# First FFN product: float32 on two row halves of the TensorE array in place of two float32r products

**Trace summary.** The page is one execution under the profiler, slowest core; times in us unless marked ns, Lnnn a source line. Parts: engine busy times, 40 slices in busy tenths (PEclk is TensorE's granted clock), DMA queues, the critical chain, the costliest instruction groups (busy, mean ns, idle before and its releaser), DMA issues.

```text
span 216.2 us, 4299 instructions
## 1 busy us (share of the span) xinstructions
PE 208.2 (96%) x1453; PEld 170.0 (79%) x1453; DVE 132.5 (61%) x468; ACT 122.2 (57%) x208; POOL 4.5 (2%) x27
## 2 busy tenths in 40 slices
PE   7999999989899999999999999999999999999990
PEld 3899999964469879779779689689699599576750
DVE  1454433435364768868868868858958732877642
ACT  2454334336674386495595594594682896386420
POOL 2000000012200000000000000000000000000000
PEclk9999999999999999999999999999999999999999
DMA  6463530000000000000000000000000000023335
GB/s 151 90 155 66 122 64 0 0 0 0 3 3 0 0 3 0 5 0 0 0 0 0 0 0 0 0 0 0 0 0 0 3 2 0 0 77 113 99 112 171
DMA packets 14868, 6.69 MB, mean 31 GB/s; under 512 B 7912, under 2 KB 14792, under 8 KB 14856
## 3 DMA queue, kind: packets, MB, share of 16 engines
q1 hardware_dynamic: 14568, 6.27, 11.1%
q10 hardware_dynamic: 288, 0.27, 0.4%
HBM read 3.48 MB, written 3.06 MB: 30 GB/s over the span
## 4 chain that ended last, share of the span: by engine, by line
PE 95%; DVE 1%; issue 1%; ACT 1%; DVEq 0%; ACTq 0%
PE bank L493 30%; PE bank L363 15%; PE bank L476 8%; PE bank L477 7%; PE bank L478 7%; PE bank L525 5%; PE bank L316 4%; PE bank L573 3%; PE bank L512 3%; PE bank L513 3%; PE bank L439 2%; PE bank L448 2%; PE bank L333 1%; PE bank L338 1%; PE bank L456 1%
## 5 line engine op out<-in xcount | busy, mean ns | idle before, releaser
L493 PE MATMUL bank<-z,e 128*128 128x129 f32 (+1 forms) x576 | 69.3, 276 | 0.0
L493 PEld LDWEIGHTS bank<-z,e 128*128 128x128 f32 (+1 forms) x576 | 67.3, 190 | 0.9
L676 ACT ACTIVATE e<-bank,shift_c 128x746 f32<-128x746 f32 x48 | 42.3, 882 | 25.4 <-PE bank L478 23.9
L477 PE MATMUL bank<-zt_lo,zt_hi 128*128 128x373 f16 x96 | 30.8, 321 | 0.1
L478 PE MATMUL bank<-zt_hi,zt_lo 128*128 128x373 f16 x96 | 30.8, 321 | 0.0
L476 PE MATMUL bank<-zt_hi 128*128 128x373 f16 x94 | 30.4, 324 | 0.2
L722 ACT ACTIVATE g<-bank,fc_bias 128x374 f32<-128x374 f32 x32 | 15.7, 574 | 11.0 <-PE bank L513 11.0
L637 ACT ACTIVATE y<-bank,bias_c 128x373 f32 (+1 forms) x16 | 9.1, 572 | 20.0 <-PE bank L363 20.0
L795 DVE BATCH_NORM_STATS2 bn<-y (+1 forms) x16 | 8.8, 548 | 17.9 <-ACT y L637 17.9
L690 ACT ACTIVATE n<-h,ln_off,ln_rstd 128x128 f32<-128x128 f32 x48 | 19.3, 487 | 0.0
L929 DVE TENSOR_SCALAR z<-h,ln_mean,ln_rstd 128x128 f32<-128x128 f32 x42 | 11.4, 343 | 10.4 <-ACT h L668 10.4
(11 more groups left out here) (137 smaller groups left out, 295.0 us busy)
## 6 DMA issues: line engine op xcount, KB each, us to landing
out<-r SPq DMA_DIRECT2D x8, 256.0 KB
xin<-in_x SPq DMA_DIRECT2D x8, 160.0 KB
out<-r SPq DMA_DIRECT2D x8, 117.0 KB
xin<-in_x SPq DMA_DIRECT2D x8, 74.4 KB
xin<-in_x SPq DMA_DIRECT2D x16, 32.0 KB
fc_rows<-in_L_ffn_fc_w SPq DMA_DIRECT2D x1, 256.0 KB, 3.2
xin<-in_x SPq DMA_DIRECT2D x8, 29.2 KB
wpad<-in_L_tok_W ACTq DMA_DIRECT2D x1, 200.0 KB, 3.3
```

Source lines behind the costliest of these rows:

```text
L477: nc.tensor.matmul(dst, zt_hi[:, at:at + P], zt_lo[:, cols], start=False, stop=False)
L493: last = nc.tensor.matmul(o_ps[:, par, j * (C + 1):(j + 1) * (C + 1)], e[0:rows, k, tile_cols(i):tile_cols(i) + P], z[zu][0:rows, k, :], s ...
L676: nc.scalar.activation(e[:, i, 0:T].rearrange("p (a n) -> p a n", a=2), s_ps[:, i % 2, :, 0:NP], ACT.Exp, bias=shift_c[:, :]).then_inc(e_o ...
```

**Starting point.**

- time, median of 3: 218.06 us (217.8 to 218.76)
- the profiled execution: time / span: 219.49 us / 216.2 us
- TensorE busy: 208.2 us (96% of the span), 1453 instructions
- weight loads busy: 170.0 us (79%)
- VectorE busy: 132.5 us (61%)
- ScalarE busy: 122.2 us (57%)
- GpSimd busy: 4.5 us (2%)
- chain that ended last: TensorE 95%, VectorE 1%, ScalarE 1%, issue 1%
- lines 512 and 513 (the first FFN product): 3% of that chain each
- granted TensorE clock: 0.998

**Task.**

```python
h = tok(x)
h = h + attn(layernorm(h))
h = h + ffn(layernorm(h))

def ffn(x, fc1_w, fc1_b, fc2_w, fc2_b):
    ll, lh, hl, hh = haar_dwt2(x)          # ll = (a + b + c + d) * 0.5, half the rows and channels
    ll_up = interp_linear_last(ll, c)      # 64 -> 128 channels
    h = gelu(einsum('bfc,hc->bfh', ll_up, fc1_w) + fc1_b)     # 512 hidden
    ll_new = einsum('bfh,oh->bfo', h, fc2_w) + fc2_b          # 64
    return haar_idwt2(ll_new, lh, hl, hh)
```

**Change tried.** The folded weights are stored once, in float32 and doubled (`scale=2.0`), as 128 rows that hold the same 64 rows twice; the band is stored twice at a quarter of the sum (`ll_two`), in float32 and without the split into a rounded half and the rest. Each chunk of `hidden` is now one float32 product over 64 rows, even chunks on the upper and odd chunks on the lower row half of the array, in place of two float32r products over 128 rows. GELU and the reuse of the four PSUM banks wait for two chunks at a time. One ScalarE copy and GpSimd's subtraction for the weights go, with the wait for it. Two hunks that only declare semaphores are left out.

```diff
@@ -80,8 +80,7 @@
         w_hi = sb("w_hi", [P, 2, SPAN + 1, C], F32R)
         w_lo = sb("w_lo", [P, 2, SPAN + 1, C], F32R)
         fc1_t = sb("fc1_t", [C, HID])
-        fc1_hi = sb("fc1_hi", [P, HID], F32R)
-        fc1_lo = sb("fc1_lo", [P, HID], F32R)
+        fc1_fold = sb("fc1_fold", [P, HID])
         fc2_t = sb("fc2_t", [P, KC, CH])
 
         xin = [sb(f"xin{u}", [P, NB, XW]) for u in range(2)]
@@ -121,13 +120,12 @@
         ln_off = sb("ln_off", [P, NT])
         q = sb("q", [P, NB, C])
         ll2 = sb("ll2", [P, NB, CH])
-        ll_hl = sb("ll_hl", [P, NB, 2, CH], F32R)
-        ll_t = sb("ll_t", [P, B, NPE], F32R)
+        ll_two = sb("ll_two", [P, NB, 2, CH])
+        ll_t = sb("ll_t", [P, B, NPE])
         r = sb("r", [P, B, NB, 2, C])
 
         g = [sb(f"g{u}", [P, KC, NPE]) for u in range(2)]
         u_sb = [sb(f"u_sb{u}", [P, NB * P]) for u in range(2)]
-        fc1_raw = g[0][:, 1:3, :].rearrange("p k n -> p (k n)")[:, 0:HID]
 
 
         bank03 = ps("bank03", [P, 4, 512])
@@ -300,11 +297,6 @@
 
             pool.wait_ge(ln0_step, 4)
             pool.tensor_tensor(ln_rstd[:, NT:], ln_var[:, NT:], minus_half[:, :], ALU.pow).then_inc(rstd0_ok, 1)
-
-            pool.wait_ge(folded_ok, 1)
-            pool.wait_ge(zt_lo_ok, 1)
-            pool.tensor_tensor(fc1_lo[:, :], fc1_raw, fc1_hi[:, :].bitcast(FP32), ALU.subtract)\
-                .then_inc(fold_ok, 1)
 
 
         @block.tensor
@@ -450,11 +442,11 @@
                 last.then_inc(z_tr, 1)
 
             def transpose_ll(b, dst):
-                pe.wait_ge(ll_lo_ok, b + 1)
+                pe.wait_ge(ll_two_ok, b + 1)
                 for j in range(NB):
                     rows = min(P, NPE - P * j)
                     last = nc.tensor.transpose(dst[:, P * j:P * j + rows],
-                                               ll_hl[0:rows, j, :, :].rearrange("p a c -> p (a c)").bitcast(FP32),
+                                               ll_two[0:rows, j, :, :].rearrange("p a c -> p (a c)"),
                                                ident[0:rows, 0:rows])
                 last.then_inc(ll_tr, 1)
 
@@ -507,11 +499,10 @@
                     if isinstance(b, int) and b == 0:
                         pe.wait_ge(e_ok, B * NT)
                     else:
-                        pe.wait_ge(g_ok, KC * b - (KC - 1) + k)
-                    rhs = ll_t[:, b, :]
-                    nc.tensor.matmul(f_ps[:, k, 0:NPE], fc1_hi[:, P * k:P * k + P], rhs, start=True, stop=False)
-                    nc.tensor.matmul(f_ps[:, k, 0:NPE], fc1_lo[:, P * k:P * k + P], rhs, start=False, stop=True)\
-                      .then_inc(f_mm, 1)
+                        pe.wait_ge(g_ok, KC * b - (KC - 1) + (k | 1))
+                    rows = slice(CH * (k % 2), CH * (k % 2) + CH)
+                    nc.tensor.matmul(f_ps[:, k, 0:NPE], fc1_fold[rows, P * k:P * k + P], ll_t[rows, b, :],
+                                     start=True, stop=True).then_inc(f_mm, 1)
 
             def project(b, u):
 
@@ -539,7 +530,6 @@
                 attend(b, u, 0)
                 attend(b, u, 1)
                 if last:
-                    pe.wait_ge(fold_ok, 1)
                     hidden(0)
                 attend(b, u, 2)
                 if last:
@@ -718,7 +708,7 @@
                 if b >= 2:
                     act.wait_ge(u_mm, b - 1)
                 for k in range(KC):
-                    act.wait_ge(f_mm, KC * b + k + 1)
+                    act.wait_ge(f_mm, KC * b + (k | 1) + 1)
                     nc.scalar.activation(g[u][:, k, :], f_ps[:, k, 0:NPE], ACT.Gelu,
                                          bias=fc1_bias[:, k:k + 1]).then_inc(g_ok, 1)
 
@@ -728,8 +718,7 @@
                 nc.scalar.activation(h_ch[:, 0:NB * P], y[:, 0:NB * P], ACT.Identity,
                                      bias=bn_shift[:, :], scale=bn_scale[:, :]).then_inc(h_ch_ok, 1)
                 act.wait_ge(fold_mm, 1)
-                nc.scalar.activation(fc1_hi[:, :], fold_ps, ACT.Copy)
-                nc.scalar.activation(fc1_raw, fold_ps, ACT.Copy).then_inc(folded_ok, 1)
+                nc.scalar.activation(fc1_fold[:, :], fold_ps, ACT.Copy, scale=2.0).then_inc(folded_ok, 1)
                 for par in range(2):
                     if par == 0:
                         act.wait_ge(st_even_ok, 1)
@@ -914,11 +903,8 @@
                 nc.vector.tensor_tensor(ll2[:, :, :], qv[:, :, :, 0], qv[:, :, :, 1], ALU.add).then_inc(ll2_ok, 1)
                 dve.wait_ge(ll2_ok, b + 1)
                 dve.wait_ge(ll_tr, b + 1)
-                nc.vector.tensor_scalar(ll_hl[:, :, 0, :], ll2[:, :, :], 0.5, None, ALU.mult).then_inc(ll_hi_ok, 1)
-                dve.wait_ge(ll_hi_ok, b + 1)
-                nc.vector.scalar_tensor_tensor(ll_hl[:, :, 1, :], ll2[:, :, :], 0.5,
-                                               ll_hl[:, :, 0, :].bitcast(FP32), ALU.mult, ALU.subtract)\
-                  .then_inc(ll_lo_ok, 1)
+                nc.vector.tensor_scalar(ll_two[:, :, :, :], ll2[:, :, :].unsqueeze(2).broadcast_to((P, NB, 2, CH)),
+                                        0.25, None, ALU.mult).then_inc(ll_two_ok, 1)
 
             def first_norm(b, u):
 
@@ -1015,7 +1001,7 @@
                 else:
                     dve.wait_ge(ll_t_ok, b + 2)
                 nc.vector.scalar_tensor_tensor(u_sb[u][:, 0:NPE], u_ps[:, u, 0:NPE], fc2_bias[:, :],
-                                               ll_t[:, b, :].bitcast(FP32), ALU.add, ALU.subtract)\
+                                               ll_t[:, b, :], ALU.add, ALU.subtract)\
                   .then_inc(u_ok, 1)
 
             def finish(b, u):
```

More of the change, by code:

```diff
@@ L180, in tower_kernel @@
         folded_ok = sem("folded_ok")
-        fold_ok = sem("fold_ok")
         h_ch_ok = sem("h_ch_ok")
@@ L200, in tower_kernel @@
         rden_ok, h2_ok, n_ok = sem("rden_ok"), sem("h2_ok"), sem("n_ok")
-        q_ok, ll2_ok, ll_hi_ok, ll_lo_ok = sem("q_ok"), sem("ll2_ok"), sem("ll_hi_ok"), sem("ll_lo_ok")
+        q_ok, ll2_ok, ll_two_ok = sem("q_ok"), sem("ll2_ok"), sem("ll_two_ok")
         r_ok = sem("r_ok")
```

**After the run.** Change in run time: +0.42%.

The kernel takes 218.92 us (median of 20 runs) after the change, against 218.09 us (median of 20 runs) before: a ratio of 1.0042, with a 95% interval of 1.0027 to 1.0058, so 0.6 to 1.3 us slower; the two medians alone give 1.0038. One of the 20 runs after took 738.74 us and is left out of the ratio as slow, and nothing on record says why it was. The profiled executions have the same span, 216.2 us. That agreement is chance: other executions on record span 215.4 to 216.1 us before and 216.3 to 217.2 us after without it, and in the profile of after the first stage, where the change touches only the copies of the folded weights, ended 1.02 us earlier. So the two are compared from the start of attention on.

The account below looks back on a forecast made before the run. The prediction took TensorE alone to bound the kernel; 0.3 us for the first products in eight batches plus about 0.2 us for each of two returns to the whole array gave +0.7 us, so 218.8 us, range 217.4 to 222.5.

Parts of the forecast that it names:

- TensorE alone bounds the kernel there: Attention loop and tail: TensorE busy 19.95 us of 20 and 10.00 of 10, so other engines' lost work buys nothing.
- the row halves run side by side: First FFN product: if both row halves overlap, eight float32 records take 1.27 us, plus the cost of changing the array split.
- The estimate of 0.316 us for one float32 record: First FFN product: one float32 record of 374 columns, estimated from transposes of 128 columns at 0.108 us each.
- The strongest rival: First FFN product: row halves don't overlap, eight records take 2.53 us, 1.16 more per batch, about 227.3 us; no separate chance.
- The 1.41 us for the product, taken over from the column halves: First FFN product: 1.41 us as in the second product, against 1.37 before; 0.04 more in eight batches, 0.3 us.
- going back to the whole array costs about 0.2 us: Attention products behind two of the first FFN products: return to the whole array may cost about 0.2 us each time.
- the coarser GELU wait costs nothing: GELU behind the first FFN product: half a microsecond of delay fits in before the next first product, so no cost.
- the forecast rise of 0.7 us: Whole kernel: the summed terms make it 0.7 us slower, to 218.8 us.

**Why the prediction was right, and where its terms were off.**

The prediction was 218.8 us, 0.7 us above before; measured were 218.92 us and a ratio of 1.0042 (1.0027 to 1.0058).

The main cause: each first FFN product now changes how the TensorE array is split (whole, row halves or column halves), and each change that could be isolated cost 0.15 to 0.20 us of TensorE time, while TensorE is the engine that sets the end. Without that price the new product would be the faster one. Issued a second time right behind themselves, the eight float32 records on the two row halves took 1.26 us, less than the 1.37 us of the eight float32r records before the change; behind full-array work they took 1.46 us. The price showed with all four products on one row half too (2.71 us against 2.52 us over the whole array), where nothing runs side by side and a median record lasts as long as over the whole array (474 and 477 ns). The way back costs the same again: the attention products behind the first two of these products took 1.54 and 2.88 us after the change, and 1.34 and 2.68 us both before it and with the product over the whole array.

Most batches already had two such changes: into the column halves of the second product, and back out for the spreading product (0.87 us for six records, against 0.65 us for six transposes between full-array work). The change makes it three: whole array to row halves, row halves to column halves, column halves to whole array. The two old ones cost what they did: 1.41 us for the second product and 0.87 us for the spreading product, before and after. So a batch gains 0.11 us by the faster records and loses 0.20 us by the one change that is new.

The Trainium skill states on its page TensorEngine Tiling (Array Packing), section Key Properties, that changing the tiling mode, unlike changing the tile, drains the engine. The traces agree, with 0.15 to 0.20 us at each change whose cost could be isolated, and with none between the upper and the lower row half, whose eight records take half of the whole array's time.

Point by point:

- That TensorE alone bounds the kernel there, so that what the other engines lose buys nothing, held. TensorE stays busy 19.93 us of 20 in the loop and 10.00 of 10 in the tail. A ScalarE copy at the start went away, and from the copy of the turned first weights to the start of attention it still took 10.51 us (45.80 to 56.31), against 10.50 before (46.83 to 57.33).
- That the row halves run side by side, as the column halves do, held: 1.26 us for eight records against 2.52 us over the whole array. The estimate of 0.316 us for one float32 record held with it (2.52 us for eight). The strongest rival was that they don't, with 2.53 us per batch and 227.3 us in all; that is about what the kernel does when the same product is given the whole array: 2.52 us and 226.31 us.
- The 1.41 us for the product, taken over from the column halves, was the term that was too small. It measured 1.46 us, so about 0.09 us more than before in seven batches and not 0.04 in eight: 0.6 us, where 0.3 was expected.
- That going back to the whole array costs about 0.2 us behind each of the two products that stand in the attention held: 0.20 and 0.20 us. A third such place was overlooked, the last turn of the low band behind the seventh product (0.47 us against 0.32).
- Overlooked on the other side: the third product follows a second product directly, and before the change it paid for the way out of the column halves itself (1.56 us). It became 0.10 us shorter.
- That the coarser GELU wait costs nothing held. With waits for single chunks put back alone the kernel took 218.98 us, and its chain from the start of attention on was 154.02 us, the same as with the coarse waits. GELU did start about half a microsecond later behind its product (0.96 us against 0.45), but hardly by the coarser wait: with single waits it was 0.92 us, so the two chunks of a pair finish nearly together. The delay fits into the time of the next products.

The terms add up to 1.06 us by the chain, which itself is 1.04 us longer from the start of attention on. The medians differ by 0.83 us, and the interval of 0.6 to 1.3 us holds both. The mechanism was right, but that the median came within 0.12 us of the forecast is partly luck: by the chain the forecast rise of 0.7 us was a third of a microsecond too small, and one of the overlooked terms made up for part of another.

**What to carry to other kernels.**

Count a product on row or column halves of TensorE with two terms: the streaming time, which two halves side by side cut in half, and a fixed price (0.15 to 0.20 us here) each time the split of the array changes. A short product between others of another split pays it on both sides, so put work of one split together; by these numbers a half-array product with more columns would carry the price more easily, which no run here tried. Where TensorE has no gaps, work taken off the other engines does not shorten the kernel.

**What the runs showed of the hardware that was not expected.**

- A change of the split costs the instructions behind it about the same whatever they are: 0.20 us for row halves behind the whole array (1.46 against 1.26 us) and 0.19 us with one half alone (2.71 against 2.52 us), 0.19 us for the whole array behind column halves (2.71 against 2.52 us), 0.20 us for attention products and 0.15 us for transposes behind row halves. Row halves directly behind column halves take the same 1.46 us as behind the whole array. The change into the column halves was never left out in a run: eight records took 1.41 us there behind the whole array and behind row halves alike.
- In the first stage of the profile of before, three transposes of 128 columns took 0.62 us; the profile of after has three in 0.32 us at the same place, and the window view gives a granted clock of 1.00 in both stretches. But the trace's records of the granted clock begin only at 7.22 us before and at 4.23 us after, at 1.0 in both, so the view's figure ahead of that rests on no record. Before, the transposes took twice as long up to 7.31 us; that agrees with the lower level of the clock (0.5, recorded at the end of both traces) up to its first record, which is an inference. This is part of why attention started 1.02 us earlier in the profile of after, though nothing there was changed.
